# A graph and expert layer on one core: node batches normalized on ScalarE, late place masks in two ScalarE passes, a new order on VectorE and one rare part

### Which function is being tuned?

```python
edge_index = jnp.stack([src, dst])                       # 106250 edges sorted by dst, 6250 nodes, 256 columns
xn = _layernorm(x)
# edges: silu([xn[src], edge_attr] @ W + b), summed per dst node, then normalized per node
msgs = jax.nn.silu(jnp.concatenate([xn[source], edge_features], -1) @ W + b)
agg = jax.ops.segment_sum(msgs, target, num_segments=6250)
gnn = (agg - mean(agg)) * rsqrt(var(agg) + 1e-3) * gamma + beta
# linear attention over all nodes: k and v normalized per head of 64
mix = einsum(q, einsum(k, v)) / n @ Wout.T + bout
x = x + gnn + mix
# experts: each node row goes to the one of 32 experts with the largest logit
xf = _layernorm(x)
idx = argmax(xf @ router_w.T + router_b)
x = x + relu(relu(xf @ W1[idx] + b1[idx]) @ W2[idx] + b2[idx])
```

### Which lines change?

It has four parts. In `c_norm` VectorE no longer makes the normalized rows; it makes a shift, minus mean times rstd, and ScalarE makes the rows as rstd times row plus shift. From supertile 39 on ScalarE makes the place mask as relu(1 - |iota - place|), in two passes. On VectorE the pages and ranks of a batch move from chunk offset 12 to 13 and ahead of the masks, the bias of the x rows from -1 to 2, the second moments from 4 to 5 and to the end of the chunk, and the block add from offset 6 to 7. The branches at the end become one, with the second inside it, and the part inside runs all expert tiles again in a short loop (`rerun_*`) that is not taken here. Two semaphores are merged.

```diff
-        after_region = banks[0:EXPERTS, 6, P:P + 2]
+        after_region = banks[0:EXPERTS, 7, P + 2:P + 4]
...
         def c_norm(dve, n, k, m=CB):
             c_invert(dve, k, 1, m)
             if later(k):
-
-                dve.wait_ge(S.turned, k * 2)
+                dve.wait_ge(S.xf_made, k)
+            dve.scalar_tensor_tensor(out=c_buf.shift[:, 0:m], in0=c_buf.moments[:, 0:m, 0], scalar=-1.0, in1=c_buf.rstd[:, 0:m],
+                                     op0=ALU.mult, op1=ALU.mult)
             dve.tensor_copy(c_rows(n, m)[:, :, MEAN], c_buf.moments[:, 0:m, 0])
-            dve.tensor_copy(c_rows(n, m)[:, :, RSTD], c_buf.rstd[:, 0:m])
+            dve.tensor_copy(c_rows(n, m)[:, :, RSTD], c_buf.rstd[:, 0:m]).then_inc(S.shifts_made, 1)
+
+        def c_normalize(act, n, k, m=CB):
+            act.wait_ge(S.shifts_made, k + 1)
+            if later(k):
+
+                act.wait_ge(S.turned, k * 2)
             for j in range(m):
-                ins = dve.tensor_scalar(c_buf.xf[:, j:j + 1, :], node_rows[:, bass.ds(n * CB + j, 1), 0:D],
-                                        c_buf.moments[:, j, 0:1], c_buf.rstd[:, j:j + 1], ALU.subtract, ALU.mult)
+                ins = act.activation(c_buf.xf[:, j:j + 1, :], node_rows[:, bass.ds(n * CB + j, 1), 0:D], ACT.Identity,
+                                     bias=c_buf.shift[:, j:j + 1], scale=c_buf.rstd[:, j:j + 1])
             ins.then_inc(S.xf_made, 1)
...
-            PLACE, COPY_WINDOW, ADD_BLOCK = 5, 4, 6
+            ACT_PLACES = 39
+            PLACE, COPY_WINDOW, ADD_BLOCK = 5, 4, 7
...
# VectorE, chunk n
+                        b = batch_at(n, 13)
+                        if b is not None:
+                            c_pages(dve, b)
+                            c_ranks(dve, b, b)
                         s = supertile_at(n, -1)
                         if s is not None and s >= 1:
                             make_mask(s)
                         s = supertile_at(n, 2)
-                        if s is not None:
+                        if s is not None and s < ACT_PLACES:
                             make_place(s)
...
-                        b = batch_at(n, 12)
-                        if b is not None:
-                            c_pages(dve, b)
...
-                        b = batch_at(n, 12)
-                        if b is not None:
-                            c_ranks(dve, b, b)
...
-                        b = batch_at(n, -1)
-                        if b is not None:
-                            c_rows_bias(dve, b)
...
                             c_centre(dve, b, b)
+                            c_rows_bias(dve, b)
...
-                        b = batch_at(n, 4)
-                        if b is not None:
-                            c_moments(dve, b, b, 1)
                         b = batch_at(n, 16)
                         if b is not None:
                             c_offsets(dve, b)
+                        b = batch_at(n, 5)
+                        if b is not None:
+                            c_moments(dve, b, b, 1)
...
# ScalarE
+                    def make_place(s):
+                        act.wait_ge(placed, s - 1)
+                        act.wait_ge(place_made, s)
+                        act.activation(place_mask[:, s % 2, :], iota[:, :], ACT.Abs, bias=place[:, s:s + 1], scale=-1.0).then_inc(place_distance, 1)
+                        act.wait_ge(place_distance, s + 1 - ACT_PLACES)
+                        act.activation(place_mask[:, s % 2, :], place_mask[:, s % 2, :], ACT.Relu, bias=ones[:, 0:1], scale=-1.0).then_inc(place_made, 1)
...
                         silu(n)
+                        s = supertile_at(n, 2)
+                        if s is not None and s >= ACT_PLACES:
+                            make_place(s)
...
+                        b = batch_at(n, 6)
+                        if b is not None:
+                            c_normalize(act, b, b)
...
                     b = CN - 2
+                    c_normalize(act, b, b)
                     copy_window(NS - 1)
                     for part in range(2):
                         c_copy(act, b, part)
                     c_root(act, b + 1, 0, C_LAST)
                     c_root(act, b + 1, 1, C_LAST)
+                    c_normalize(act, b + 1, b + 1, C_LAST)
...
# the end
-            more = nc.values_load(more_i[0:1, 0:1], min_val=0, max_val=1)
-            with nc.If(more):
...
-            any_missed = nc.values_load(miss_i[0:1, 0:1], min_val=0, max_val=1)
...
-            with nc.If(any_missed):
...
+            rare = nc.values_load(rare_i[0:1, 0:1], min_val=0, max_val=1)
+            with nc.If(rare):
+                any_missed = nc.values_load(miss_i[0:1, 0:1], min_val=0, max_val=1)
+                with nc.If(any_missed):
```

More of the change, by code:

```diff
@@ L265, in program @@
             rstd = sb("c_rstd", [P, C_LAST])
+            shift = sb("c_shift", [P, C_LAST])
             xf = node_work[:, 2 * C_LAST:3 * C_LAST, :]
@@ L324, in program @@
             centred = sem("centred")
+            shifts_made = sem("shifts_made")
             xf_made = sem("xf_made")
@@ L698, in c_pe, with c_act @@
             c_spread(pe, k)
-        def c_act(act, k, m=CB):
+        def c_act(act, n, k, m=CB):
             c_root(act, k, 0, m)
             c_root(act, k, 1, m)
+            c_normalize(act, n, k, m)
             for part in range(2):
@@ L852, in program @@
             place_made = sem("place_made")
+            place_distance = sem("place_distance")
             window_copied = sem("window_copied")
@@ L942, in program @@
             b1_pairs = sb_b("b1_pairs", [P, SLOT_TILES // 2])
-            more_f = sb_b("more_f", [P, 1])
-            more_i = sb_b("more_i", [P, 1], I32)
+            fits_f = sb_b("fits_f", [P, 1])
+            rare_i = sb_b("rare_i", [P, 1], I32)
             d_steps = sem("d_steps")
@@ L1137, in run_vector, with rerun_sync, rerun_pool @@
                     add_result(end - 1, q)
+            PAIRS_DONE = MAIN * HALF
+            ALL_PAIRS = ITERS * HALF
+            def rerun_sync(sp):
+                with sp.Fori(0, ALL_PAIRS) as u:
+                    sp.wait_ge(result_made, u + PAIRS_DONE)
+                    sp.dma_start(slot_rows[:, 0:2, :], slot_tiles[:, bass.ds(u * 2, 2), :]).then_inc(rows_landed[0], 16)
+            def rerun_pool(pool):
+                with pool.Fori(0, ALL_PAIRS) as u:
+                    pool.wait_ge(result_made, u + PAIRS_DONE + 1)
+                    pool.sem_inc(tick, 1)
+                    for a in range(2):
+                        pool.indirect_dma_start(out, bass.IndirectOffsetOnAxis(ap=node[:, a:a + 1], axis=0), result[:, a, :], None,
+                                                bounds_check=NT * P - 1, oob_is_err=False).then_inc(result_stored[0], 16)
+                pool.wait_ge(result_stored[0], 64 * MAIN + 32 * ALL_PAIRS)
@@ new lines, in rerun_tensor @@
+            def rerun_tensor(pe):
+                with pe.Fori(0, ALL_PAIRS) as u:
+                    pe.wait_ge(slots_normed, u + PAIRS_DONE + 1)
+                    pe.wait_ge(slots_t_made, u + PAIRS_DONE)
+                    for a in range(2):
+                        for k in range(KC):
+                            cols = slice(k * P, (k + 1) * P)
+                            ins = pe.transpose(banks[:, 0, a * D + k * P:a * D + (k + 1) * P], slot_xf[:, 0, a, cols], ident[:, :])
+                    ins.then_inc(slots_turned, 1)
+                    pe.wait_ge(slots_t_made, u + PAIRS_DONE + 1)
+                    pe.wait_ge(weights_picked, u + PAIRS_DONE + 1)
+                    pe.wait_ge(hidden_t_made, u + PAIRS_DONE)
+                    for k in range(KC):
+                        for a in range(2):
+                            ins = pe.matmul(banks[a * HID:(a + 1) * HID, 2, 0:P], weights[:, 0, a, k * HID:(k + 1) * HID],
+                                            slot_xt[:, 0, a, k * P:(k + 1) * P], start=(k == 0), stop=(k == KC - 1))
+                    ins.then_inc(hidden_summed, 1)
+                    pe.wait_ge(result_made, u + PAIRS_DONE)
+                    pe.wait_ge(chosen_spread, u + PAIRS_DONE + 1)
+                    for a in range(2):
+                        rows = slice(a * HID, (a + 1) * HID)
+                        pe.matmul(banks[:, 4 + a, 0:D], chosen_rows[rows, 0, :], b2_split[rows, :], start=True, stop=False)
+                    pe.wait_ge(hidden_t_made, u + PAIRS_DONE + 1)
+                    for a in range(2):
+                        rows = slice(a * HID, (a + 1) * HID)
+                        ins = pe.matmul(banks[:, 4 + a, 0:D], hidden_t[rows, 0, :], weights[rows, 0, a, KC * HID:PICK], start=False, stop=True)
+                    ins.then_inc(result_summed, 1)
@@ new lines, in rerun_scalar @@
+            def rerun_scalar(act):
+                with act.Fori(0, ALL_PAIRS) as u:
+                    act.wait_ge(result_summed, u + PAIRS_DONE)
+                    for a in range(2):
```

(186 more changed lines are left out.)

113 lines of the change are left out of this document (6 added, 107 removed).

### Where does the old version spend its time?

How to read it: one execution, slowest core, us unless ns; L and a number is a source line. 1 busy time by engine, 2 the same in 40 slices (tenths; PEclk the granted TensorE clock), 3 DMA queues, 4 the chain that set the end, 5 groups by cost and what they waited for, 6 DMA issues and landing times.

```text
span 1250.6 us, 20792 instructions
## 1 busy us (share of the span) xinstructions
PE 1062.4 (85%) x6821; PEld 628.8 (50%) x6821; DVE 852.6 (68%) x2140; ACT 716.1 (57%) x998; POOL 916.7 (73%) x962
## 2 busy tenths in 40 slices
PE   7998999988999999996677897787898887863882
PEld 6874444444545545453344555455555554543551
DVE  5786777765666566565576777777788878884762
ACT  2245888877888878893244444444444444411872
POOL 7777777777777777777777777777777777752675
PEclk8997999999999999998888778888777778765997
DMA  9996666665555665555655555555555555468561
GB/s 297 371 328 189 174 176 196 175 169 164 166 165 170 181 175 171 162 144 175 160 144 156 162 146 153 156 152 156 155 151 154 152 154 159 156 167 211 182 193 39
DMA packets 145258, 219.04 MB, mean 175 GB/s; under 512 B 23333, under 2 KB 114733, under 8 KB 145152
## 3 DMA queue, kind: packets, MB, share of 16 engines
q0 software_dynamic: 45376, 122.14, 33.0%
q1 hardware_dynamic: 99776, 95.58, 27.6%
HBM read 181.19 MB, written 38.41 MB: 176 GB/s over the span
## 4 chain that ended last, share of the span: by engine, by line
PE 31%; POOL 30%; DVE 19%; issue 14%; DMA 4%; DVEq 0%; SPq 0%; POOLq 0%; ACT 0%; ACTq 0%
POOL msg L1321 28%; PE banks L1392 8%; PE banks L1497 4%; DVE msg L1637 4%; PE banks L1420 4%; PE banks L1429 4%; PE banks L1443 3%; POOL out L985 1%; DVE c_stats L515 1%; DMA out<-msg,node 1%; PE banks L1398 1%; DMA msg<-y_dram,src_i 1%; DVE node_work L581 1%; DVE node_work L563 1%; PE banks L1486 1%
## 5 line engine op out<-in xcount | busy, mean ns | idle before, releaser
L1321 POOL DMA_INDIRECT msg<-y_dram,src_i x778 | 750.2, 964 | 238.3 <-issue 234.0
L1637 DVE TENSOR_TENSOR msg<-msg,banks 128x1024 f32<-128x1024 f32 x210 | 255.9, 1219 | 223.3 <-DMA msg<-y_dram,src_i 114.1
L1984 ACT ACTIVATE msg<-msg 128x1024 f32<-128x1024 f32 x210 | 222.0, 1057 | 286.3 <-DVE msg L1637 283.3
L1392 PE MATMUL banks<-w_edge,attr_sb 64*128 64x256 f32 x1680 | 276.2, 453 | 118.0 <-DVE msg L1637 117.7
L1392 PEld LDWEIGHTS banks<-w_edge,attr_sb 64*128 64x128 f32 x1680 | 166.2, 210 | 210.0 <-issue 97.3
L1443 PE MATMUL banks<-node_rows 128*128 128x512 f32 x392 | 191.3, 610 | 0.0
L1420 PE MATMUL banks<-msg,mask 128*32 128x256 f32 x1680 | 152.9, 440 | 0.0
L1443 PEld LDWEIGHTS banks<-node_rows 128*128 128x128 f32 x392 | 69.7, 191 | 75.6 <-issue 71.6
L1984 ACT ACT_TABLE_LOAD x79 | 101.4, 1283 | 1.4
L1429 PE MATMUL banks<-window,place_mask 128*128 128x256 f32 x280 | 89.0, 447 | 0.0
L985 POOL DMA_INDIRECT out<-msg,node x64 | 63.7, 996 | 32.2 <-issue 16.5
(11 more groups left out here) (240 smaller groups left out, 1494.0 us busy)
## 6 DMA issues: line engine op xcount, KB each, us to landing
attr_sb<-in_attr SPq DMA_DIRECT2D x140, 192.0 KB
msg<-y_dram,src_i POOLq DMA_INDIRECT x778
sorted_in<-empty_row SPq DMA_DIRECT2D x16, 650.0 KB
msg<-sorted_in SPq DMA_DIRECT2D x16, 520.0 KB, 4.1
node_rows<-xt_dram SPq DMA_DIRECT2D x49, 128.0 KB, 4.3
y_dram<-msg SPq DMA_DIRECT2D x12, 512.0 KB, 6.8
xt_dram<-acc SPq DMA_DIRECT2D x12, 512.0 KB, 8.8
node_work<-xt_dram SPq DMA_DIRECT2D x15, 384.0 KB, 3.7
```

The costliest lines, as they stand in the source:

```text
L1321: pool.indirect_dma_start(msg[:, c, g, :], None, y_dram, bass.IndirectOffsetOnAxis(ap=src_i[:, n * GROUPS + g:n * GROUPS + g + 1], axis=0) ...
L1392: ins = pe.matmul(banks[:, a, g * D:(g + 1) * D], attr_sb[rows, s % 2, k, g, :], w_edge[rows, :], start=True, stop=not last_kept)
L1637: dve.tensor_tensor(m, m, banks[:, 0:2, :], ALU.add).then_inc(msg_added, 1)
L1984: act.activation(msg[:, c, :, :], msg[:, c, :, :], ACT.Silu).then_inc(silu_done, 1)
```

### How long did it take before?

| | before |
|---|---|
| median of 3 runs | 1253.29 us (1251.39 to 1254.02) |
| profiled execution, time / span | 1252.52 us / 1250.6 us |
| busy in the span: PE, DVE, ACT, POOL | 85%, 68%, 57%, 73% |
| 850 to 1000 us: PE, DVE, ACT, POOL busy | 131.15, 119.23, 67.57, 114.23 us of 150 |
| 850 to 1000 us: granted clock of TensorE | 0.74 of full speed |
| 130 to 400 us: PE busy, granted clock | 261.90 us of 270, 0.99 |

### What did the forecast say?

The prediction took the node stage's VectorE and TensorE loop as the bound, with the gain capped by GpSimd. About 19 us before the expert stage plus 1 us for one branch fewer: 1253.3 - 20 = 1233 us, range 1226 to 1246.

### What happened to the run time?

Change in run time: -1.2%.

The changed kernel takes 1237.89 us (median of 4 runs, 1231.97 to 1243.15) against 1252.49 us: a ratio of 0.9881, 95% interval 0.9835 to 0.9928, or 14.6 us less. The time forecast was 1233 us, in a range of 1226 to 1246.

What follows compares the result with a forecast made beforehand.

Steps and rivals of the forecast that it cites:

- That the loop lagged and the change would free it: Node stage: VectorE and TensorE loop ends about 35 us after the last gather starts; about 25 us less lag expected.
- That both kinds of saving add up: Node-stage loop: removed waits up to 40.7 us, plus normalizing 12.2 and masks 8.6 us taken from VectorE.
- The size of the lag that can be won: End of edge loop: of about 35 us a gather's landing explains a few; about 25 go, last add near 1070 us.
- The cap itself: Node stage: GpSimd caps the gain; its gathers and scatters get no shorter, and it idles 23.2 us for slots.
- The tail within 1 us: After the last add: time stays within 1 us; ScalarE's rows come a little later, VectorE is free earlier.
- ScalarE as a new bottleneck: Normalizing and two passes delay SiLU and window copies; TensorE waits, 90 chunks cost 0.1 us net each: 1262 us; slower 0.03.
- One branch less, 1 us: End of the program: one branch fewer gains 1 us.
- The 19 us before the expert stage: Before the expert stage: about 19 us gained, after GpSimd's cap and a tail kept within 1 us.
- GpSimd's 23.2 us of waiting for slots: Before its last scatters GpSimd sits idle 23.2 us for slots; given as what caps the gain.

Runs made afterwards that it cites:

- new order and new rare part: Changed kernel with both moves to ScalarE undone: VectorE makes normalized rows and every place mask, in the new order, rare part still new; 1239.30 us, ratio 0.9895.
- rare part alone: Kernel before with only its end new: one branch with the second inside, short loop not taken, one merged semaphore; 1252.96 us, ratio 0.9989.

### Why the forecast held, and which of its steps did not

**The main cause.** In the node stage the loop of VectorE and TensorE was slower than the gathers and ended 34.8 us after the last of them started. The change lets that loop keep up with the gathers, and the lag, from the start of the last gather to the start of the last add of a chunk, shrinks to 15.0 us. The number that shows it: leaving out 12 late gathers, about 15 us of GpSimd's time, changed the kernel before by nothing (ratio 1.0010, interval 0.9990 to 1.0030), and took 11.5 us from the changed one (ratio to the kernel before 0.9788, 0.9743 to 0.9833, instead of 0.9881, 0.9835 to 0.9928). So the loop set the end before, and the issue of the gathers sets it now.

The same lag, worked out chunk by chunk from the timelines, from the start of a chunk's last gather to the start of its add (us, chunks counted from 0 to 209):

| kernel | chunk 131 | 173 | 203 | 209 |
|---|---|---|---|---|
| before | 3.0 | 24.8 | 23.2 | 34.8 |
| changed | 2.8 | 5.2 | 3.8 | 15.0 |
| new order and new rare part | 2.8 | 4.2 | 3.9 | 14.8 |
| moves to ScalarE alone | 2.8 | 14.6 | 7.8 | 17.4 |

For chunk 203 of the kernel before, the add and the last gather, then those of the changed kernel:

```profile
1063.98 1.22 DVE L1637 TENSOR_TENSOR msg<-msg,banks 128x1024 f32<-128x1024 f32 x1
...
1040.78 0.95 POOL L1321 DMA_INDIRECT msg<-y_dram,src_i  x1 [0.30 <-issue]
```

```profile
1052.71 1.22 DVE L1724 TENSOR_TENSOR msg<-msg,banks 128x1024 f32<-128x1024 f32 x1 [0.52 <-DMA msg<-y_dram,src_i]
...
1048.95 0.95 POOL L1408 DMA_INDIRECT msg<-y_dram,src_i  x1 [0.30 <-issue]
```

**That the loop lagged and the change would free it: right.** VectorE waited 40.7 us for place matmuls, x rows and counts from 720 to 1100 us. Of this 3.4 us are left, at the very end, with 6.4 us of idle time before the block adds that has no releaser in the profile. New waits have come: 42.8 us for gathers, 7.0 for the matmuls that the slot numbers need, and 5.2 for ScalarE's roots. A saving that turns into a wait for the gathers has reached the cap.

**That both kinds of saving add up: wrong.** The forecast summed removed waits and moved work. With the new order and the new rare part, but without the moved work, the kernel gained 12.8 us; with the two moves to ScalarE alone 14.0; with everything 14.6. The rare part alone gave 2.0 us, so the order itself accounts for about 11 of the 12.8 (an estimate). The kernel before lost 21.8 us to the gathers in the seven batches from chunk 131 to 173, 3.1 us per batch, and nothing more up to chunk 203. The waits are worth up to 3.4 us per batch (40.7 us over twelve), the moved work 1.7 (1.1 for the rows, which are 12.2 us over eleven batches, and two masks of 0.4, less a shift of 0.2). So the new order alone keeps the lag at 4 us, and the moved work added to it becomes idle time: VectorE waits 42.8 us for gathers instead of 33.5. The moved work alone about halves the growth: the lag reaches 14.6 us at chunk 173 and is down to 7.8 at chunk 203. It ends 2.4 us above the changed kernel's lag without having waited for the gathers from 720 us on.

**The size of the lag that can be won: mis-sized.** The forecast said that a gather's landing explains only a few of the 35 us and that 25 would go. It was 19.8 in the profiled execution. By the table the lag that the loop had built up was 23.2 us at chunk 203, and 19.4 of it went. The last six chunks add 11.6 us before and 11.2 after, whether the loop had kept up or not. The last three chunks have one gather each, which GpSimd issues in 3.75 us, but each still takes the loop a full round. VectorE's adds in the changed kernel show it; the first two still waited for a gather:

```profile
1052.71 1.22 DVE L1724 TENSOR_TENSOR msg<-msg,banks 128x1024 f32<-128x1024 f32 x1 [0.52 <-DMA msg<-y_dram,src_i]
...
1057.14 1.22 DVE L1724 TENSOR_TENSOR msg<-msg,banks 128x1024 f32<-128x1024 f32 x1 [1.29 <-DMA msg<-y_dram,src_i]
...
1063.12 1.22 DVE L1724 TENSOR_TENSOR msg<-msg,banks 128x1024 f32<-128x1024 f32 x1 [0.61 <-PE banks L1479]
...
1072.13 1.21 DVE L1724 TENSOR_TENSOR msg<-msg,banks 128x1024 f32<-128x1024 f32 x1
...
1077.75 1.21 DVE L1724 TENSOR_TENSOR msg<-msg,banks 128x1024 f32<-128x1024 f32 x1
...
1083.12 1.22 DVE L1724 TENSOR_TENSOR msg<-msg,banks 128x1024 f32<-128x1024 f32 x1
```

Up to 1057.14 us the loop is at the heels of the gathers. The last three adds (1072.13, 1077.75, 1083.12 us) are 5.5 us apart, and no gather holds them. So a lag near 15 us remains even in a loop that keeps up; in the four kernels that have the new order, the moves or both, and all gathers, it is 14.8 to 17.4 us. Whether a shorter round would lower it is not shown.

**The cap itself: named, but taken as fixed.** The forecast held the gathers and scatters constant. In the profiled execution of the changed kernel the 778 gathers were busy 757.7 us instead of 750.2, and the last one started 8.2 us later. One part of this comes with the change: it puts the bias of the x rows right behind the centring, two operations of VectorE with two SBUF inputs in a row, and a gather that meets them is stretched. From the kernel with the new order alone, first VectorE, then GpSimd:

```profile
1006.65 1.27 DVE L546 SCALAR_TENSOR_TENSOR node_rows<-acc,c_moments,late_space 128x256 f32<-128x256 f32 x3
1007.84 0.95 DVE L554 TENSOR_TENSOR node_work<-node_work,late_space 128x768 f32<-128x768 f32 x1
```

```profile
1005.98 1.31 POOL L1404 DMA_INDIRECT msg<-y_dram,src_i  x1 [0.30 <-issue]
1007.60 2.01 POOL L1404 DMA_INDIRECT msg<-y_dram,src_i  x1 [0.30 <-issue]
1009.91 0.95 POOL L1404 DMA_INDIRECT msg<-y_dram,src_i  x1 [0.30 <-issue]
```

I worked out, from 720 to 1050 us, the mean of the gathers that meet the bias in their first half microsecond: 1.16 us (13 gathers) in the kernel before, 1.29 (12) in the changed one, 1.66 (11) with the new order alone, and 1.17 (14) with the bias put back; any other gather takes 0.95 as a rule. The Trainium skill, page "SBUF — State Buffer", section "SBUF: two separate sides", has this as an exclusive pair of ports that GpSimd and VectorE share, which a VectorE operation with two SBUF inputs holds against a GpSimd operation that reads SBUF. The durations in the trace agree with it: 2.01 us instead of 0.95; the ports themselves are not seen in it. Over the stage this is worth 1 us in the changed kernel and 5 with the new order alone, an estimate from the means above. With the bias put back the kernel took 1235.93 us against 1254.96 before (ratio 0.9843, 0.9825 to 0.9862), against 0.9881 (0.9835 to 0.9928) for the changed one: the direction fits, the intervals overlap, and of the 4.4 us between the two gains (19.0 and 14.6) 2.5 lie outside the profiled span. Of the 8.2 us, 6.7 were there already at the last gather of chunk 131 (691.3 instead of 684.6 us), mostly before 620 us, where the kernels compared do the same work; the cause is open. Before the change such a delay was hidden in the lag.

**The tail within 1 us: wrong by 2.** From the last add of a chunk to the last scatter of rows it took 53.8 instead of 51.4 us. All of it lies ahead of the last block add: 11.4 us after the last chunk's add instead of 9.1. With the new order alone it was 11.3: the second moments of the last but one batch moved from chunk 208 to chunk 209, behind that add (1.4 us). With the moves to ScalarE alone it was 10.5. There the last block add waits 3.4 us for TensorE, whose place matmul needs the last window copy, and this copy stands behind ScalarE's rows; in the changed kernel:

```profile
1089.46 1.58 ACT L590 ACTIVATE node_work<-node_rows,c_shift,c_rstd 128x256 f32<-128x256 f32 x3 [1.48 <-DVE node_rows L582]
1090.95 0.35 ACT L2073 COPY window<-banks 128x256 f32<-128x256 f32 x1
```

**ScalarE as a new bottleneck: did not come.** The feared case was that its work would hold up SiLU and the window copies, at 1262 us. It was busy 85.30 of 150 us from 850 to 1000 us, up from 67.57, and TensorE waited for its rows twice, 4.4 and 1.0 us, both after the last add of a chunk. The added functions cost no table loads: 79, 49 and 30 by line in both kernels. The Trainium skill, page "ScalarE: Activation LUTs", section "Table sets: the hidden batching unit", says that cheap functions such as relu, identity and abs are in every set; by these counts the trace agrees.

**One branch less, 1 us: about right in the sum, by two larger terms.** From the last scatter of results to the end of the measured time it took 10.45 us before and 9.62 after. Inside the profiled span this fell from 8.53 to 3.57 us, while the time outside the span rose from 1.92 to 6.05 us. With the rare part alone both moves are there as well (3.6 us inside; 4.3 outside instead of 1.6), and that kernel was 2.0 us faster, ratio 0.9989 (0.9977 to 1.0001). What fills the time outside the span no trace shows.

**The 19 us before the expert stage: too much.** In the profiled executions the last scatter of rows starts 9.2 us earlier (1136.94 instead of 1146.11), and by the medians the whole gain is 14.6 us instead of 20. The misses named above (lag, gathers, tail) all point the same way, to a smaller gain. That the time still came within 5 us of 1233 owes something to luck: the forecast took 6 us off between its 25 us of lag and its 19 of gain, and the row that it gave for this, GpSimd's 23.2 us of waiting for slots, would cap the gain at 23 and not at 19. Without that step the sum would have been near 1227, 11 us below the measured time.

### What carries over to other kernels?

Where one engine issues at a steady pace and a loop behind it falls back, measure the distance between the last issue and the last use, and take off what the shape of the last pieces needs even in a loop that keeps up; only the rest can be won. Two savings in the same loop add only until the gap is closed, so where one of them closes it the other is not needed. To learn which engine sets the end, leave some of its work out: no change means that it was not the one. Look at the lag piece by piece and not only at its end: it tells where it is built up, and which part of it arises in any case. After the gap is closed, look for what stretches the issuing engine, since its delays are no longer hidden.

### What did the runs show of the hardware?

- A gather of 128 rows takes GpSimd 0.95 us as a rule, with 0.30 us between two, in all eight kernels, and up to 2.01 us where VectorE runs two operations with two SBUF inputs in a row beside it.
- One branch in place of two at the end of the program shortened the profiled span by 5.0 us behind the last scatter, and lengthened the time outside the span by 2.7 us (rare part alone) to 4.1 us (profiled execution of the changed kernel).
- TensorE's granted clock in the node stage (850 to 1000 us) was 0.74 of full speed before, 0.89 in the changed kernel, and 0.80 in both kernels with one part alone, which gained nearly as much. The kernel before without the 12 gathers had 0.81 and gained nothing: its last add stayed at 1094.40 us. So the higher clock came with the change, but a clock of 0.81 alone brings no gain.
- The 14.6 us come with a wider spread: the four runs of the changed kernel cover 11.2 us, while the four of the kernel before that they were compared with cover 2.6 us; thirteen further runs of the kernel before covered 10.1 us, so a spread of this size also occurs without the change.
